# Graph layer on one core: side work moved out of the first superblock, 44 counted batches and 25 gathered, last superblock finished by itself

**Profile.** One profiled execution on the slowest core, in us unless ns is written; L12 is line 12 of the kernel. 1 busy time (PEld: TensorE's weight loads), 2 busy tenths in 40 slices (PEclk: granted clock), 3 DMA queues, 4 the chain that ended last, 5 costly groups with the idle time before them and its releaser, 6 DMA issues.

```text
span 494.8 us, 14192 instructions
## 1 busy us (share of the span) xinstructions
PE 428.0 (86%) x5460; PEld 362.8 (73%) x5460; DVE 354.6 (72%) x943; ACT 307.0 (62%) x599; POOL 334.7 (68%) x328
## 2 busy tenths in 40 slices
PE   1001767999999999999999999999999999999995
PEld 1001644788887888988887888887798988888894
DVE  6795696787867687778777677868777668767513
ACT  9868574666765676576566456667656556765600
POOL 2537787777777777777777777877777777773000
PEclk9999985899999999999999999999999999999999
DMA  9865314665767667767666766657676766754021
GB/s 234 213 201 161 100 38 118 209 200 176 228 196 221 174 208 218 219 192 222 204 202 191 228 188 201 234 177 231 190 220 180 221 213 190 234 177 132 3 68 51
DMA packets 74146, 89.84 MB, mean 182 GB/s; under 512 B 7502, under 2 KB 69007, under 8 KB 74077
## 3 DMA queue, kind: packets, MB, share of 16 engines
q1 hardware_dynamic: 63741, 68.47, 45.4%
q0 software_dynamic: 10336, 20.42, 14.7%
HBM read 82.45 MB, written 6.40 MB: 180 GB/s over the span
## 4 chain that ended last, share of the span: by engine, by line
PE 79%; ACT 9%; DVE 9%; issue 2%; ACTq 0%; DVEq 0%
PE bank L1124 34%; PE bank L1157 19%; PE bank L1086 11%; PE bank L1114 5%; ACT hx L579 3%; PE bank L1142 2%; PE bank L1144 2%; PE bank L1143 2%; ACT agg L569 2%; PE bank L1101 2%; DVE hot L899 2%; ACT counts L646 2%; DVE stats L719 1%; ACT h L587 1%; PE bank L1046 0%
## 5 line engine op out<-in xcount | busy, mean ns | idle before, releaser
L519 POOL DMA_INDIRECT gathered<-h_dram,idx x288 | 302.4, 1050 | 88.0 <-issue 87.7
L646 ACT CAST counts<-bank 128x490 f16<-128x490 f32 x412 | 233.8, 572 | 91.8 <-PE bank L1157 64.6
L1124 PE MATMUL bank<-counts,h 128*128 128x230 f16 (+1 forms) x1764 | 229.4, 261 | 0.0
L1124 PEld LDWEIGHTS bank<-counts,h 128*128 128x128 f16 x1764 | 169.9, 97 | 11.7
L1157 PE MATMUL bank<-hot 128*128 128x245 f16 x824 | 160.9, 278 | 10.6 <-DVE hot L899 4.2
L899 DVE TENSOR_TENSOR hot<-key,iota_key 128x980 f16<-128x980 f16 x206 | 137.2, 666 | 31.5 <-PE bank L1157 29.3
L1157 PEld LDWEIGHTS bank<-hot 128*128 128x128 f16 x824 | 73.1, 102 | 37.6 <-issue 19.6
L899 DVE TENSOR_TENSOR hot<-lane,iota_lane 128x512 f16<-128x512 f16 x206 | 86.4, 419 | 0.0
L885 DVE TENSOR_TENSOR agg<-agg,bank 128x104 f32 x95 | 24.7, 260 | 62.4 <-PE bank L1114 48.2
L635 ACT COPY part<-bank 128x128 f32<-128x128 f32 (+1 forms) x95 | 25.2, 265 | 65.6 <-PE bank L1086 47.4
L1086 PE MATMUL bank<-edge_rows,onehot 128*32 128x128 f32 x1662 | 62.0, 282 | 0.3 <-ACT hx L595 0.3
(11 more groups left out here) (135 smaller groups left out, 274.2 us busy)
## 6 DMA issues: line engine op xcount, KB each, us to landing
edge_rows<-in_edge_attr SPq DMA_DIRECT2D x69, 768.0 KB
gathered<-h_dram,idx POOLq DMA_INDIRECT x288
hx<-in_x SPq DMA_DIRECT2D x6, 448.0 KB, 6.9
h_dram<-h SPq DMA_DIRECT2D x6, 448.0 KB
x_ring<-in_x SPq DMA_DIRECT2D x10, 256.0 KB, 5.1
result<-x_ring SPq DMA_DIRECT2D x10, 256.0 KB, 2.5
counts<-in_x SPq DMA_DIRECT2D x2, 256.0 KB, 4.3
result<-counts SPq DMA_DIRECT2D x2, 256.0 KB
```

Of the source, the lines that this page charges most:

```text
L519: pool.indirect_dma_start(out=dest, out_offset=None, in_=table, in_offset=bass.IndirectOffsetOnAxis(ap=index, axis=0)).then_inc(done, 16)
L646: nc.scalar.copy(counts[s % 2][:, :, 2 * GN * n:2 * GN * (n + 1)], cnt[t % 2][:, 0:2 * KEYW].rearrange("p (n a) -> p a n", a=TILES)).then_ ...
L1124: last = nc.tensor.matmul(sums[s % 2][:, 0:SB_SIZE[s] * GN], h16[:, n // 2, n % 2, :], counts[s % 2][:, n // 2, 0:SB_SIZE[s] * GN], start= ...
```

**Starting point.**

| what | before |
|---|---|
| time, median of 3 runs (lowest to highest) | 496.24 us (495.4 to 497.02) |
| the profiled execution's own time / its span | 496.61 us / 494.8 us |
| TensorE (PE) busy | 428.0 us, 86% |
| VectorE (DVE) / ScalarE (ACT) / GpSimd (POOL) busy | 354.6 / 307.0 / 334.7 us |
| chain that ended last: PE / ACT / DVE | 79% / 9% / 9% |
| PE, product of counts and `h` (L1124, 1764 matmuls) | 229.4 us |
| PE, counting (L1157, 824 matmuls) | 160.9 us |
| DVE, one-hots of four groups (L899: keys 666 ns and lanes 419 ns, 206 of each) | 137.2 + 86.4 us |
| ACT, copy of a pair's counts (L646, 412) | 572 ns each |
| PE busy in the stretch 74 to 90 us, and granted clock | 12.41 of 16 us, 0.58 |

**Reference program.**

```python
h = jnp.maximum(_layernorm(x, axis=-1), 0.0)
# _L0_gnn_ref(h, edge_attr_128, src, dst, W, b):
agg_src = jax.ops.segment_sum(node_features[src], dst, num_segments=N_NODES)
agg_edge = jax.ops.segment_sum(edge_features, dst, num_segments=N_NODES)
h = jnp.concatenate([node_features, agg_src, agg_edge], axis=1)
h = h @ W.T + b
return jax.nn.relu(h)
# and at the end
x = x + _L0_gnn_ref(h, edge_attr_128, src, dst, L0_gnn_W, L0_gnn_b)
```

**Patch.**

- COUNT_BATCHES goes from 45 to 44: 804 groups (402 ticks) are counted in 17 superblocks of 48 groups (the last has 36); before, 824 groups in 18 of 46 (the last had 42). 25 batches are gathered, not 24.
- Items begin at tick 26 (after the first superblock); before, at tick 14.
- The first ten of the fourteen turns of `h` stand ahead of the loop, the last four in ticks 0, 2, 4 and 6.
- The rows' relative targets (`rel_of_rows`) are made in tick 6 and turned in tick 12, not ahead of the loop; the checks stand in ticks 28 to 34 and 64 to 72; the later keys are made in two rounds in ticks 36 to 52.
- The buffers of that moved work lie in columns 1500 to 3900 of the accumulator `agg`. These columns are cleared in ticks 66 to 78, the others at the start as before.
- A quad that spans the first tile of the last superblock is split there. The last final product (tiles 30 and 31) has its bias, its `hx` and its `agg[0]` products made ahead, between the two halves of the last superblock's product; after the last sum only the `agg[1]` products remain, and one VectorE instruction.

```diff
+    TURNED_EARLY = 10
+    TURN_AT = {2 * n: TURNED_EARLY + n for n in range(2 * CHUNKS - TURNED_EARLY)}
+    CLEAR_AT = {66: 0, 70: 1, 74: 2, 78: 3}
...
-    SBG = 46
+    SBG = 48
...
-    GROUPS = 824
+    GROUPS = 804
...
-    COUNT_BATCHES = 45
+    COUNT_BATCHES = 44
...
+    MID0, MID1 = 1500, 3900
...
+    LAST_TILE = (NSB - 1) * SBN // P
+    QUADS = [part for q0, q1 in QUADS for part in ([(q0, LAST_TILE), (LAST_TILE, q1)] if q0 < LAST_TILE < q1 else [(q0, q1)])]
+    FIRST_ITEM = SBP + 2
...
-        ITEM_AT[16 + (PAIRS - 20) * g // (GATHERS - 1)] = ("g", COUNT_BATCHES + g)
+        ITEM_AT[FIRST_ITEM + 2 + (PAIRS - FIRST_ITEM - 6) * g // (GATHERS - 1)] = ("g", COUNT_BATCHES + g)
...
-        t = 14 + n * (PAIRS - 17) // (FULL + 1)
+        t = FIRST_ITEM + n * (PAIRS - FIRST_ITEM - 3) // (FULL + 1)
...
         @block.scalar
...
-            clear(0)
-            clear(1)
+            for a in range(2):
+                clear(a, 0, MID0)
+                clear(a, MID1, AGG)
...
             copy_idx()
-            act.wait_ge(s_lanei, 1)
-            nc.scalar.copy(lane_f[:, 0, :], win_s[:, 0, :]).then_inc(s_lanef, 1)
-            act.wait_ge(s_laneT, 1)
-            copy_lanes(0, 1, hbank[2], 0)
-            copy_rel()
+            for k in range(4):
+                copy_turned_h(k)
+            float_lanes(0)
+            for k in range(4, 6):
+                copy_turned_h(k)
+            copy_lanes(0, half[1], 3 * P)
+            for k in range(6, TURNED_EARLY):
+                copy_turned_h(k)
...
         @block.vector
...
             for part in range(4):
-                make_keys(0, 1, part)
-            rel_of_rows()
-            dve.wait_ge(s_keyT, 1)
-            copy_keys(0, 1, made, 0)
+                make_keys(0, part)
+            copy_keys(0)
             dve.wait_ge(s_keyc, 2)
             group_onehots(0)
-            take_bases()
...
-                if t == 4:
+                if t == 6:
+                    rel_of_rows()
+                if t == 16:
+                    take_bases()
+                    dve.wait_ge(s_basec, 1)
+                    dve.wait_ge(s_clear, 4)
+                if t == 28:
                     check_spans()
...
-                if 12 <= t <= 15:
-                    make_keys(1, GCH, t - 12)
...
+                if 36 <= t <= 39:
+                    make_keys(1, t - 36)
+                if t == 42:
+                    copy_keys(1)
+                if 43 <= t <= 46:
+                    make_keys(2, t - 43)
+                if t == 49:
+                    copy_keys(2)
...
+            def last_products_ahead():
+                n = NQ - 1
+                q0, q1 = QUADS[FINALS[n]]
+                pe.wait_ge(s_b, 16)
+                pe.wait_ge(s_cntc, PAIRS)
+                pe.wait_ge(s_add, needed_edges(FINALS[n]))
+                nc.tensor.matmul(final_bank(n)[:, 0:(q1 - q0) * P].rearrange("p (t f) -> p t f", f=P), ones[0:1, 0:1].broadcast_to([1, P]),
+                                 b_all[0:1, :].unsqueeze(1).broadcast_to([1, q1 - q0, P]), start=True, stop=False)
+                for t in range(q0, q1):
+                    o = final_bank(n)[:, (t - q0) * P:(t - q0 + 1) * P]
+                    nc.tensor.matmul(o, hx[:, t, :], wT[:, 0, :], start=False, stop=False)
+                    nc.tensor.matmul(o, agg[:, 0, t * P:(t + 1) * P], wT[:, 2, :], start=False, stop=False)
```

More of the change, by code:

```diff
@@ L56, in build @@
     GMASK = GCH - 2
+    ROUNDS = [(0, 1), (1, GMASK), (GMASK, GCH)]
+    assert GMASK - 1 <= 4
     PAIRS = GROUPS // 2
@@ L70, in build @@
     FTL = FT - (FTC - 1) * P
+    MID0, MID1 = 1500, 3900
+    assert MID1 <= 90 * COUNT_BATCHES - 48
     K = 5
@@ L137, in needed, with needed_edges @@
         return max(n + [SUM_ADD[s] for s in range(NSB) if s * SBN < n1 and min((s + 1) * SBN, GROUPS * GN) > n0])
+    def needed_edges(q):
+        n0, n1 = QUADS[q][0] * P, min(QUADS[q][1] * P, nodes)
+        return max(ITEM_ADD[NUMBER[(kind, i)]] for kind, i in ITEMS if kind == "e"
+                   and LOW_STEP * i - LOW_BACK < n1 and HIGH_STEP * i + LOW_BACK + W2 > n0)
     FINAL_AT = {}
@@ L152, in build @@
     TICKS = max(max(FINAL_AT) + 2, max(ITEM_AT) + 3)
+    AHEAD = max(SUM_AT)
+    assert FINALS[NQ - 1] == QUADS.index((LAST_TILE, LAST_TILE // 4 * 4 + 4)) and XL <= 3
+    assert ADD_TICK[needed_edges(FINALS[NQ - 1])] < AHEAD
     ctx = ExitStack()
@@ L226, in build @@
         left = sb("left", [P, K])
[L229 to L237, removed]
-        rows = rows_i.bitcast(F32)
-        win_d = temporary(1, GPAD, I32).rearrange("p (c e) -> p c e", c=GCH)
-        win_s = temporary(1, GPAD, I32).rearrange("p (c e) -> p c e", c=GCH)
@@ L241, in build, with temporary, middle @@
-        tile_i = temporary(1, GPAD, I32).rearrange("p (c e) -> p c e", c=GCH)
-        beyond = temporary(1, (GCH - GMASK) * P).rearrange("p (c e) -> p c e", c=GCH - GMASK)
+        taken = [0, MID0, MID0]
+        def temporary(n, dt=F32):
+            at = taken[0]
+            taken[0] += 2 * n
+            assert taken[0] <= TILES * SBN
+            return counts_all[:, 0, at:at + 2 * n].bitcast(dt)
+        def middle(a, n, dt=F32):
+            at = taken[1 + a]
+            taken[1 + a] += n
+            assert taken[1 + a] <= MID1
+            return agg[:, a, at:at + n].bitcast(dt)
@@ L243, in build @@
+        rows_i = middle(0, BATCH, I32)
+        rows = rows_i.bitcast(F32)
+        mod32 = middle(0, P)
+        spread = middle(0, P)
+        beyond = middle(0, (GCH - GMASK) * P).rearrange("p (c e) -> p c e", c=GCH - GMASK)
+        win_d = middle(1, GPAD, I32).rearrange("p (c e) -> p c e", c=GCH)
+        win_s = middle(1, GPAD, I32).rearrange("p (c e) -> p c e", c=GCH)
+        tile_i = middle(1, 4 * P, I32).rearrange("p (c e) -> p c e", c=4)
         key_f = win_d.bitcast(F32)
         lane_f = win_s.bitcast(F32)
-        srcs_i = temporary(0, BATCH, I32)
+        srcs_i = temporary(BATCH, I32)
@@ L246, in build @@
         srcs = srcs_i.bitcast(F32)
[L247 to L253, removed]
+        w_sb = temporary(3 * P).rearrange("p (c f) -> p c f", c=3)
+        iota_i = temporary(512, I32)
@@ L254, in build @@
+        near = temporary(GPAD, I32).rearrange("p (c e) -> p c e", c=GCH)
+        near_lt = temporary(GPAD).rearrange("p (c e) -> p c e", c=GCH)
+        mod32_i = temporary(P, I32)
         seen_ok = x_ring[:, 1, :, :].rearrange("p t f -> p (t f)").bitcast(F16)
@@ L278, in build @@
         half = banks[6:8]
-        turned = banks[4:6]
+        turned = banks[6:8]
         hbank = [banks[0], banks[1], banks[3]]
@@ L371, in final_bank @@
         def final_bank(n):
-            return cnt[0] if FIRST_LATE <= n < NQ and n % 2 else made
+            return [cnt[0], made, cnt[1]][n - FIRST_LATE] if FIRST_LATE <= n < NQ else made
         def node_tiles(a, t0, t1):
@@ L437, in load_x @@
                 if q1 < TILES:
-                    sp.dma_start(to, node_tiles(x, q0, q1)).then_inc(done, 16)
+                    sp.dma_start(to[:, 0:q1 - q0, :], node_tiles(x, q0, q1)).then_inc(done, 16)
                 else:
@@ L446, in store @@
                 if q1 < TILES:
-                    sp.dma_start(node_tiles(out, q0, q1), of).then_inc(done, 16)
+                    sp.dma_start(node_tiles(out, q0, q1), of[:, 0:q1 - q0, :]).then_inc(done, 16)
                 else:
@@ L567, in _, with clear, clear_middle, float_lanes @@
         def _(act):
-            def clear(a):
-                nc.scalar.copy(agg[:, a, :], zero[:, 0:1].broadcast_to([P, AGG])).then_inc(s_clear, 1)
+            def clear(a, n0, n1):
+                nc.scalar.copy(agg[:, a, n0:n1], zero[:, 0:1].broadcast_to([P, n1 - n0])).then_inc(s_clear, 1)
+            def clear_middle(k):
+                if k == 0:
+                    act.wait_ge(s_rows, 2)
+                    act.wait_ge(s_keyf, 3)
+                    act.wait_ge(s_keyT, 3)
+                    act.wait_ge(s_laneT, 3)
+                mid = (MID0 + MID1) // 2
+                clear(k // 2, *((MID0, mid), (mid, MID1))[k % 2])
+            def float_lanes(r):
+                c0, c1 = ROUNDS[r]
+                act.wait_ge(s_lanei, r + 1)
+                nc.scalar.copy(lane_f[:, c0:c1, :], win_s[:, c0:c1, :]).then_inc(s_lanef, 1)
             def deviation(c):
@@ L596, in copy_turned_h, with copy_lanes @@
                                      hbank[k % 3][:, 0:(t1 - t0) * P].rearrange("p (t f) -> p t f", f=P), ACT.Relu).then_inc(s_hTc, 1)
-            def copy_lanes(c0, c1, bank, col):
+            def copy_lanes(r, bank, col):
+                c0, c1 = ROUNDS[r]
+                act.wait_ge(s_laneT, r + 1)
                 nc.scalar.copy(lane[:, c0 * P:c1 * P], bank[:, col:col + (c1 - c0) * P]).then_inc(s_keyc, 1)
@@ L639, in _ @@
                     s, n = divmod(t, SBP)
-                    if n == 0 and s == 1:
-                        act.wait_ge(s_rows, 2)
-                        act.wait_ge(s_laneT, 2)
```

(145 more changed lines are left out.)

**After the run.** New time over old: 0.9938, so faster.

The changed kernel took 492.39 us (median of 5 runs, 492.28 to 494.85) beside 496.94 us for the kernel before (5 runs, 495.4 to 497.87): ratio 0.9938, 95% interval 0.9914 to 0.9961 (the two medians alone give 0.9908). It is faster by less than 1%, clear of the noise but under the 2% from which a change is called faster here; 484 us were forecast, with a range of 477 to 490.5.

What follows compares the result with a forecast made beforehand. TensorE was taken as the bound behind the first superblock: products from near 72 us, tick 402 near 463 us, 2 us for gathers, then about 1.5, 11 and 4.6 us; span near 482.5 us, time 484 us, range 477 to 490.5.

Steps and rivals of the forecast that it cites:

- The last pair was to be counted near 465 us: Loop's end: tick 402 reached near 463 us, with 2 us added because GpSimd's gathers compete.
- From there to the end about 17.5 us were added: After the loop: last superblock with neighbours about 11 us, last addition about 1.5 us, store 4.6 us; span near 482.5 us.
- The loop starts near 52 us: Ahead of the loop: less clearing and no relative targets save about 3 us; start near 52 us, not 55.16.
- The first superblock takes 19 to 20 us, the products begin near 72 us: First superblock, without checks, keys and items: 19 to 20 us, not 33.4; products begin some 16 us sooner.
- TensorE's own work grows by about 6 us net: TensorE in the loop: fewer pairs and columns give back about 6 us, added batch, items, transposes and final products cost about 12.
- The moved checks stall TensorE about 4 us: In the loop: the checks moved onto VectorE stall TensorE, about 4 us.
- The 25 gathers cost 2 us more: GpSimd in the loop: at 16.2 us per batch, 25 batches last until about 457 us, landing some 5 us later; 2 us added.
- The end: from the last sum's addition to the last addition's end 1.5 us: Kernel's end: the interval from last sum to last addition's end shrinks from 7.7 us to about 1.5 us.

**Why the prediction was wrong.**

484 us were forecast, and the kernel took 492.39 us, against 496.94 us before. The main cause of the measured outcome: GpSimd's chain of gathers holds the end of the loop where it was. GpSimd issues gathers without a pause, 16.2 us per batch, and has 25 batches, not 24, while TensorE reaches its first products 14.6 us sooner and wants each batch sooner. The 23rd batch was issued at the same time in both kernels (its last gather at 425.3 and 425.4 us); before, TensorE summed it at 446.8 us, now it waited for it until 430.7 us. The last pair of the loop is counted at 468.71 us against 468.53 before: of the 14.6 us nothing is left there. Two runs show that the gathers hold it. With the checks of the rows left out, TensorE's other stalls went, but the waits for gathered rows rose from 2.6 to 8.4 us, the last pair was counted at 468.55 us and the kernel took 494.94 us, no gain. With GpSimd issuing only 24 batches, and TensorE's work unchanged, the last pair came at 464.32 us and the kernel took 488.94 us; with the checks left out as well, it took 482.12 us. The second cause is those checks, which now stand on VectorE while TensorE is full: 7.3 us of the loop as soon as the gathers no longer hide them.

Two steps of the forecast failed, by its own sum (span 482.5 us forecast, 491.7 measured). The last pair was to be counted near 465 us, with 2 us added for the gathers; it came at 468.71 us, 3.7 us later, where the gathers hold it. From there to the end about 17.5 us were added, and it took 23.0 us, 5.5 us more. The larger part of the miss is thus the end, where a wait of 4.5 us between the last product and its addition was put at nothing; the other is the gathers taken as an addend.

Point by point:

- *The loop starts near 52 us.* Right: 52.44 us. The wait of VectorE for the cleared accumulator went.
- *The first superblock takes 19 to 20 us, the products begin near 72 us.* Nearly: 21.5 us, 73.95 us. The gain was 14.6 us, not 16.
- *TensorE's own work grows by about 6 us net.* Too much: with 24 batches issued and no checks the loop grew by 3.1 us (383.1 us against 380.0).
- *The moved checks stall TensorE about 4 us.* Too small: 7.3 us (390.4 us of loop with them, 383.1 without, 24 batches issued in both). From 74 to 90 us TensorE was busy only 11.33 of 16 us, and from 90 to 100 us the granted clock was 0.83. The waits were seen coming, the clock behind them was not. That the growth of the work was put 3 us too high and the checks 3 us too low nearly cancels in the sum, which is luck.
- *The 25 gathers cost 2 us more.* Here the mechanism was named but priced wrongly. The forecast had the end of the chain right (457 us; the last gather started at 457.5 us) and added a surcharge. But the gathers are a second path beside TensorE's, and the later path sets the time; the sum of the other terms does not. Nor does it bind at the last batch: the longest wait came at the 23rd. In the changed kernel this takes 4.3 us of the loop (394.8 against 390.4 us with 24 batches issued), and the 7.3 us of the checks, taken away alone, went into it too.
- *The end: from the last sum's addition to the last addition's end 1.5 us.* This interval was right and beside the point: 485.13 to 486.70 us. The addition itself came late. The last superblock's product ended at 480.64 us (476.67 + 3.97), and its addition started 4.5 us later, against 0.9 us before (481.58 to 482.49); the forecast's sum has no term for it. The products made ahead were to stand between the two halves of that product; in the trace they start at 480.57 us, behind the second half. They, the tail's placing and two more quads are behind the sum in TensorE's list, and VectorE, which works its list in order, does the tail's addition (482.90 us) and the first of those quads (484.32 us) before it. From the last product to the last addition's end it is 6.1 us, against 8.6 before; the forecast took off 6.2 us and got 2.6. This is read from the trace: no run moved this work, and in the runs with other gathers or without checks the end stayed as long, 22.4 to 23.1 us from the last pair's count.

**What to carry to other kernels.**

When work is moved so that one engine runs ahead, write down for every other engine when its own unbroken chain delivers, and not only its last piece; the later path is the forecast, and a gain on one path is worth only its distance to the next. A change that shortens one path and lengthens another (here one batch less to count, one more to gather) should be priced on both. A stall that can be seen is not what its removal is worth: here 4 us of visible stalls gave nothing while a wait of 2.6 us stood behind them, and both together gave 10 us. Work that is made ahead on one engine still delays what stands behind it in the lists: here an addition started 4.5 us after the product that it needed.

**What the runs showed of the hardware.**

A gather of 128 rows by indirect DMA held GpSimd for a median of 946 ns plus 0.30 us of issue, and with the longer ones (up to 2.7 us) twelve took 16.2 us, in the kernel before and in the changed one. GpSimd waited for no transfer between them, and the DMA share was 0.72 between 200 and 300 us; what makes some gathers longer no run here shows. The Trainium skill, "DMA: Bandwidth & Descriptors", section "SWDGE vs HWDGE vs iDMA", says that the descriptors of DMAs issued from GpSimd are computed by software on it. The trace does not show that work itself; it fits, with GpSimd held for each gather and, from its first gather of `h` to its last, idle only for issue.

Occupancy did not show which engine set the end. The Trainium skill, "Perfetto Trace Analysis", section "Identifying the Most-Contended Engine", goes by occupancy for GpSimd and VectorE. Both stood at 71% here, and GpSimd's chain was the one without slack: its idle time from gather to gather was all issue. With 12 of its 300 gathers left out beside the checks, the kernel took 482.12 us and not 494.94. Here the chain of waits decided, not the share.

A short wait cost TensorE more than its length: around the wait of 2.04 us that ended at 430.74 us the granted clock was 0.83 from 430 to 440 us, so that some of that time ran at 1.2 GHz. With GpSimd's gathers cut to eleven of twelve the wait was gone and the granted clock was 1.00 over the same 10 us:

```profile
430.00:440.00 10.00, 10.00 (x142) 8.53 (x134) 6.61 (x17) 6.51 (x13) 6.26 (x5) 1.00 0.63 185
```

From the sum of that batch to the last pair's count the changed kernel took 37.97 us (430.74 to 468.71), and 36.44 us with 24 batches issued and no such wait (427.88 to 464.32): 1.5 us on top of the wait itself.
